# A decoder layer on one core: stack loads by parts, one ScalarE table for log and exp, later fills, merged copies, new step sequences

**Profiler page.** One profiled execution on the slowest core, in us unless ns is written; L12 is line 12 of the kernel. 1 busy time (PEld: TensorE's weight loads), 2 busy tenths in 40 slices (PEclk: granted clock), 3 DMA queues, 4 the chain that ended last, 5 costly groups with the idle time before them and its releaser, 6 DMA issues.

```text
span 476.8 us, 7948 instructions
## 1 busy us (share of the span) xinstructions
PE 397.8 (83%) x2916; PEld 286.3 (60%) x2916; DVE 288.8 (61%) x791; ACT 204.5 (43%) x317; POOL 112.4 (24%) x135
## 2 busy tenths in 40 slices
PE   1968986587888988987688899999788899888996
PEld 1745665233566765645535776687554588766884
DVE  1386655704669864156616977778424668942875
ACT  1352156474244474575495762114388311034110
POOL 6024233410244130243600045330200142000100
PEclk9979997979898999999899999999899999999999
DMA  8910401703055013023760004540310018000000
GB/s 286 421 39 2 78 12 34 121 2 67 1 114 107 1 45 71 1 52 73 138 128 1 14 13 77 112 88 1 82 22 2 23 34 164 2 25 1 1 23 22
DMA packets 20789, 29.81 MB, mean 63 GB/s; under 512 B 2384, under 2 KB 18064, under 8 KB 19088
## 3 DMA queue, kind: packets, MB, share of 16 engines
q1 hardware_dynamic: 20752, 29.31, 26.1%
HBM read 21.86 MB, written 7.34 MB: 61 GB/s over the span
## 4 chain that ended last, share of the span: by engine, by line
PE 56%; DVE 21%; issue 9%; ACT 9%; POOL 5%; DMA 0%; SPq 0%; DVEq 0%; ACTq 0%; POOLq 0%
PE pair L812 6%; DVE conv L1135 6%; PE outs L648 5%; PE pair L828 4%; PE last_bank L812 4%; PE pair L629 3%; ACT probs L947 3%; PE pair L575 2%; DVE fmx L1340 2%; PE last_bank L488 2%; PE pair L488 2%; PE pair L719 2%; ACT probs L967 1%; PE pair L527 1%; PE pair L556 1%
## 5 line engine op out<-in xcount | busy, mean ns | idle before, releaser
L947 ACT ACTIVATE probs<-pair 128x1024 f32<-128x1024 f32 x64 | 61.2, 1027 | 20.0 <-PE pair L629 19.5
L812 PE MATMUL pair<-hT,w_experts 128*128 128x256 f32 x168 | 40.6, 390 | 0.0
L648 PE MATMUL outs<-probs,xvals 128*32 128x256 f32 x512 | 36.0, 401 | 2.1 <-ACT probs L947 2.1
L1495 POOL TENSOR_SCALAR rstd<-mv 128x2 f32<-128x2 f32 x16 | 3.7, 231 | 135.9 <-DVE mv L1078 79.8
L812 PEld LDWEIGHTS pair<-hT,w_experts 128*128 128x128 f32 x168 | 32.3, 194 | 4.6
L967 ACT ACTIVATE probs<-pair 128x768 f32<-128x768 f32 x32 | 24.2, 810 | 22.5 <-PE pair L748 22.5
L1340 DVE TENSOR_REDUCE fmx<-pair 128x4 f32<-128x1024 f32 (+1 forms) x24 | 28.2, 1218 | 8.4 <-PE pair L721 8.3
L488 PE MATMUL pair<-xnT,w_w_in 128*128 128x256 f32 x120 | 31.0, 411 | 0.0
L1135 DVE SCALAR_TENSOR_TENSOR conv<-pair,w_mixer,conv 128x255 f32<-128x255 f32 (+2 forms) x66 | 28.1, 475 | 3.5 <-ACT conv L883 2.7
L1541 POOL TENSOR_TENSOR R<-w_shape,dA 128x1024 f32<-128x1024 f32 x8 | 15.2, 1897 | 60.2 <-DVE dA L1123 41.2
L629 PE MATMUL pair<-stack_xq,stack_xk 48*128 48x256 bf16 x256 | 22.8, 283 | 7.0 <-ACT probs L947 3.7
(11 more groups left out here) (299 smaller groups left out, 908.2 us busy)
## 6 DMA issues: line engine op xcount, KB each, us to landing
w_experts<-pack_experts SPq DMA_DIRECT2D x1, 3072.0 KB, 16.0
scratch_xk<-parts_xk SPq DMA_DIRECT2D x12, 128.0 KB, 1.9
stack_xk<-scratch_xk SPq DMA_DIRECT2D x8, 192.0 KB
scratch_xq<-parts_xq SPq DMA_DIRECT2D x12, 128.0 KB, 1.8
stack_xq<-scratch_xq SPq DMA_DIRECT2D x8, 192.0 KB
scratch_fk<-parts_xk SPq DMA_DIRECT2D x12, 128.0 KB, 1.8
stack_fk<-scratch_fk SPq DMA_DIRECT2D x4, 384.0 KB, 4.9
scratch_fq<-parts_xq SPq DMA_DIRECT2D x12, 128.0 KB, 5.0
```

Source lines behind the costliest of these rows:

```text
L648: last = mm(o[32 * j:32 * j + 32, :], xvals[b][:, kt, head, :], probs(f"x{n}", b, j // 2)[:, j % 2, kt * SEQ:(kt + 1) * SEQ], start=i == 0 ...
L812: last = mm(work(f"e{e}", b, 0)[:, g * SEQ:(g + 1) * SEQ], gate_up[:, e, k, g, :], hT[b][:, k, :], start=k == 0, stop=k == KD - 1)
L947: run(probs(f"x{n}", b, i)[:, :, :].rearrange("p a n -> p (a n)"), pair(f"x{n}", b, i)[:, :], ACT.Exp, scale=float(XD) ** -0.5).then_inc(s ...
```

**Old kernel.**

| | before |
|---|---|
| median of 3 runs | 477.49 us (475.63 to 482.93) |
| the profiled execution | 478.63 us, span 476.8 us |
| granted TensorE clock, mean | 0.964 |
| TensorE (PE) busy | 397.8 us, 83% of the span |
| VectorE (DVE) busy | 288.8 us, 61% |
| ScalarE (ACT) busy | 204.5 us, 43% |
| GpSimd (POOL) busy | 112.4 us, 24% |
| chain that ended last | PE 56%, DVE 21%, issue 9%, ACT 9%, POOL 5%, DMA 0% |

**Task.**

```python
def rmsnorm_heads(t):                                    # queries and keys of the cross attention, per head
    return t * rsqrt(mean(t * t, axis=-1) + 1e-6)

x = x + mixer(layernorm(x))                              # W_in, causal conv, SiLU, state space scan, gated norm, W_out
q, k, v = rmsnorm_heads(q(layernorm(x))), rmsnorm_heads(k(ctx)), v(ctx)
x = x + softmax(q @ k.T / sqrt(8)) @ v                   # 32 heads
y = layernorm(x)
h = y + causal_attention(rmsnorm(y) * ln1) @ o_w         # latent projections, rotary halves, 16 heads
x = x + h + shared_expert(g(h)) + top2_of_7_experts(g(h))
```

**Patch.** The orders of all five engines are new strings. The other parts:

- Causal attention's stacks are read one part at a time: the first rounded part is written at step `fk_f` or `fq_f`, and each part is read back as soon as it is written, to its one, two or three groups of rows. Six reads take the place of three. The cross attention's stacks are read when two parts are there, and the groups that need the third come last. `parts` may be overwritten when the stack is read, not when the parts are written.
- ScalarE loads its function tables by hand: one set for log and exp, loaded after the Square of a head normalisation, and one with tanh.
- POOL's fills of the stacks and value tiles stand after the first batch's first rstd and after `dt_abs`.
- TensorE runs 12 bf16 products of a zeroed tile at its start.
- Copies that were made per token tile and per four heads are made in one instruction each.

```diff
+WARM = 12
-    "parts_k": {"xk_f": [("xk_to_dram", 48, 47, "xk_m")], "fk_f": [("fk_to_dram", 48, 47, "fk_m")]},
+    "parts_k": {"xk_f": [("xk_stack", 96, 95, "xk_m")], "fk_f": [("fk_stack", 96, 95, "fk_m")]},
...
-            def split(kind, b, stack_tile, used):
...
-                sync.wait_ge(s[f"{kind}_to_dram"], 16 * 3 * (b + 1))
...
-                for n, base in ((3, 0), (2, 3), (1, 5)):
...
+            def cross_split(kind, b):
+                d, stack_tile = dram[b][KIND[kind]], xstack[kind][b]
+                for g in range(2):
+                    sync.wait_ge(s[f"{kind}_rounded"], 2 * b + g + 1)
+                    part_out(kind, b, g, f"{kind}_to_dram")
+                sync.wait_ge(s[f"{kind}_diffs"], 2 * b + 2)
+                part_out(kind, b, 2, f"{kind}_last")
+                sync.wait_ge(s[f"{kind}_to_dram"], 16 * 2 * (b + 1))
                 if b >= NST:
+                    sync.wait_ge(s["xs_ps"], 16 * (b - NST + 1))
+                for n, base in ((2, 3), (1, 5), (3, 0)):
+                    if n == 3:
+                        sync.wait_ge(s[f"{kind}_last"], 16 * (b + 1))
...
+            ROWS = {"fk": ((0, 3, 5), (1, 4), (2,)), "fq": ((2, 4, 5), (1, 3), (0,))}
+            def part_in(kind, b, g):
+                sync.wait_ge(s[f"{kind}_part{g}"], 16 * (b + 1))
+                if b >= NST:
+                    sync.wait_ge(s["fs_ps"], 8 * (b - NST + 1))
+                else:
                     sync.wait_ge(s["pool_init"], NST)
+                for n in ROWS[kind][g]:
+                    sync.dma_start(fstack[kind][b][AD * n:AD * (n + 1), :, :],
+                                   dram[b][KIND[kind]][g].rearrange("a (d q) t -> (a d) q t", d=AR))\
+                        .then_inc(s[f"{kind}_stack"], 16)
+            def hi_out(kind, b):
+                sync.wait_ge(s[f"{kind}_rounded"], 2 * b + 1)
+                part_out(kind, b, 0, f"{kind}_part0")
+            def keys(b):
+                sync.wait_ge(s["fk_rounded"], 2 * b + 2)
+                part_out("fk", b, 1, "fk_part1")
+                part_in("fk", b, 0)
+            def queries(b):
+                sync.wait_ge(s["fq_rounded"], 2 * b + 2)
+                part_out("fq", b, 1, "fq_part1")
+                for kind in ("fk", "fq"):
+                    sync.wait_ge(s[f"{kind}_diffs"], 2 * b + 2)
+                    part_out(kind, b, 2, f"{kind}_part2")
+                part_in("fq", b, 0)
+                for g in (1, 2):
+                    for kind in ("fk", "fq"):
+                        part_in(kind, b, g)
...
+            pe.wait_ge(s["dve_chain"], 1)
+            idle = sg[0][:, :].bitcast(BF16)
+            for _ in range(WARM):
+                mm(outs_ps[:, :], idle[:, 0:P], idle[:, :], start=True, stop=True)
...
+            def functions(name):
+                if table[0] != name:
+                    nc.scalar.preload_act_table_set(name)
+                    table[0] = name
...
             def dt(b):
+                functions("natural_log_exp_and_others")
...
             def xbc_gate(b):
+                functions("exp_and_others")
...
             def heads_p(kind, b):
...
                 run(full[kind][:, :], work(f"{kind}_p", b)[:, :], ACT.Square).then_inc(s[f"{kind}_sq"], 1)
+                functions("natural_log_exp_and_others")
...
             def expert(b, e):
                 n = NE * b + e
+                functions("exp_and_others")
...
-                for t in range(T):
-                    for i in range(3):
...
-                            last = vec.tensor_copy(
-                                xvals[b][:, t, 4 * n:4 * n + 4, 9 * i:9 * i + XD],
...
+                for i in range(3):
+                    last = vec.tensor_copy(quads[:, :, i::3, :, 9 * i:9 * i + XD], dims[:, :, i::3, :, :])
...
+            def fills():
+                pool.wait_ge(s["rstd0"], 1)
+                pool.wait_ge(s["dt_abs"], 1)
...
             def ln(i, b):
                 pool.wait_ge(s[f"mv{i}"], b + 1)
                 inv_sqrt(rstd[b][:, i, :], mv[b][:, i, :, 1]).then_inc(s[f"rstd{i}"], 1)
+                if b == 0 and i == 0:
+                    fills()
```

More of the change, by code:

```diff
@@ L79 @@
     "PE": (
[L80 to L83, removed]
+        "000010000aaa00a0000000a020a110b10110b01010030b011b10b101101100000000100200110000000c221221b2012c"
@@ L84 @@
+        "2102000122021c0c20101210020c02001201011212111212112112d2122012c1012011101303121d20032220222d2211"
+        "11121dd131303231111232133310122122233311022d3213330320132230023232323320322220022312132333133123"
+        "3133332132313333313111212332121222333333323223333333333232323233333233333333"
     ),
     "ACT": (
-        "000a00010a0a10a000200010000000a0b11b0011100a1bb0111b011112100000000000100b000021000021022221c122"
-        "2c0131c2001020121c00021021002000000212201212201c11111210211132211110d1032d201d11222212222c212022"
@@ L88 @@
-        "11d3211330313112121113103313212333d332123333210302231d020122233330222221221222233031320033133333"
-        "1233212133333333121111332112133232323332233233323333333223233333332233333333"
+        "000000010aaa000020a01000000103a0b11010001b010b1111bb001011100a200000010010000000201021220122111c"
+        "00220bc20212c0010021220c002010012c11021121121210121212102120d21112310011301c20120d11222222111221"
+        "d1dd131332303211d1012123321122203123223113213331301303320302233322022332223022232132333003213331"
@@ L90 @@
+        "3233233331112333311111312321223332333332232233233333333223323233233333333333"
     ),
     "DVE": (
[L92 to L95, removed]
+        "a0000000a0a01a00a00000010b20a1010200001bb0100001101b111010111b00000001001002301000020102212b2211"
@@ L96 @@
+        "00112c1cc01020220020c0120120011002c02121211121221211201211200122031003c11101d122220d1032d2222122"
+        "0111d111d131323313132110222113222331223213013d33130320123233030232322323220312230212201323333213"
+        "3333331132332123333131312121121233233332323223333333332333232323333233333333"
     ),
     "POOL": (
-        "0000000000000aa01a110a100000b11a11b000000000111101a1b100bb200001000001200200021b002122001c102010"
-        "22210120112c210022122221001c000120000002011211113111cc0d21d2201c2112d210101222111232221213301311"
@@ L100 @@
-        "02323d23232332203332013dd32232112312303111312133112312210320111030331222102323332333223113333323"
-        "2133230323333022231211121132111333333333332333233333223222223333232233333333"
+        "0000000aaa00aa0000001000002000000b00b1110111b110bb00a000100001120111b0121000010003120212022011c1"
+        "12c11002110022c221221c212002101231c11101121302121021022122000d020012020001110212213dd130222d3223"
+        "d322013133233003211122311102c2112211131331132311123020200222222131113133122332122320233333333333"
@@ L102 @@
+        "333333331222231023301113113331d323332323333332333322333322222222333333333333"
     ),
     "SP": (
[L104 to L107, removed]
+        "a000010000aa0a0a00a00000000000000000110bb0b0b0000000000000101b0101023110112121110101011b2011121c"
@@ L108 @@
+        "1110200021210220220c212cc21222c222212222200211111211111112010111000cd01001222032d103dd2222322223"
+        "0131121221121112d113133330323132203230331330333223332130d221030002202132333333332333333333333113"
+        "2202231111212113131121211133122223333223322231222223233333323333333333333333"
     ),
@@ L123 @@
 WORK = {
-    "l1b": [("xnT", 1, 0, "l1c")], "dta": [("dt_raw", 1, 0, "dta")],
+    "l1b": [("xnT", 1, 0, "l1c")], "dta": [("dt_abs", 1, 0, "dta")],
     **{f"inx{i}": [("taps", 6, 2 * i + 1, f"inx{i}")] for i in range(3)},
@@ L129 @@
     "ob": [("gate_ms", 1, 0, "ob"), ("x1", 1, 0, "ob")],
-    "ctx": [("ctxT", 1, 0, "ctx")], "xk_p": [("xk_full", 1, 0, "xk_f")], "xk_s": [("xk_ln", 1, 0, "xk_s")],
+    "ctx": [("ctxT", 1, 0, "ctx")], "xk_p": [("xk_full", 1, 0, "xk_f")], "xk_s": [("xk_rs", 1, 0, "xk_s")],
     "xv": [("xv", 1, 0, "xv")],
-    "l2b": [("xnT2", 1, 0, "l2c")], "xq_p": [("xq_full", 1, 0, "xq_f")], "xq_s": [("xq_ln", 1, 0, "xq_s")],
+    "l2b": [("xnT2", 1, 0, "l2c")], "xq_p": [("xq_full", 1, 0, "xq_f")], "xq_s": [("xq_rs", 1, 0, "xq_s")],
     **{f"xb{n}": [("xo", 3, n, f"xb{n}")] for n in range(3)},
@@ L161 @@
     "full_q": {"xq_p": [("xq_diffs", 2, 1, "xq_m")], "pb": [("fq_diffs", 2, 1, "fq_m")]},
-    "parts_k": {"xk_f": [("xk_to_dram", 48, 47, "xk_m")], "fk_f": [("fk_to_dram", 48, 47, "fk_m")]},
-    "parts_q": {"xq_f": [("xq_to_dram", 48, 47, "xq_m")], "fq_f": [("fq_to_dram", 48, 47, "fq_m")]},
+    "parts_k": {"xk_f": [("xk_stack", 96, 95, "xk_m")], "fk_f": [("fk_stack", 96, 95, "fk_m")]},
+    "parts_q": {"xq_f": [("xq_stack", 96, 95, "xq_m")], "fq_f": [("fq_stack", 96, 95, "fq_m")]},
 }
@@ L396, in ctx, with part_out @@
                     sync.dma_start(ctx_t[b + 1][:], c_d[b + 1]).then_inc(s["ctx_in"], 16)
-            def split(kind, b, stack_tile, used):
+            def part_out(kind, b, g, done):
                 d = dram[b][KIND[kind]]
[L401 to L408, removed]
```

(120 more changed lines are left out.)

**Estimate beforehand.** TensorE as a whole bounds the kernel, its order set by short chains between engines; only its 79 us idle can be won. Savings of 6 + 2.7 + 3 + 1 = 12.7 us take 477.49 to about 465 us, range 454 to 480.

**Outcome.** New time over old: 0.9618, so faster.

The changed kernel takes 458.44 us (median of 4 runs, 456.98 to 463.56) against 476.81 us of the kernel before (with a fourth run added to the three above): a ratio of 0.9618, 95% interval 0.9562 to 0.9673, or 18.4 us less. Times here are medians of all runs of a kernel, while ratios leave out the runs that took over 1.5% longer than the fastest of their kernel, so a ratio need not be the quotient of two medians. The profiled execution took 463.56 us, the slowest of the four; its granted clock was 0.952 on average, and that of the others 0.958 to 0.966.

A forecast was written before the change was run, and what follows sets the result against it.

The forecast's parts named there:

- Tables: Head normalisations on ScalarE: one table for Ln and Exp removes 18 us of loads, 6 us of them on the path.
- The start: POOL's buffer fills moved behind the first rstd, for which xn waited 3.75 us: about 2.7 us saved.
- Merged copies: VectorE: 64 value copies become 12, 24 reciprocals become 12; 5 us of its time, 3 us on the path.
- Stack loads and sequences: Stack loads begun with the first part, plus the new sequences: 1 us together, since DMA was 0% of the chain.
- The way to the other side: New sequences and six smaller stack loads on one in-order queue add some 4 us of waits per batch before scores: 481 us.
- Idle products: TensorE before 7 us: they give nothing, since the granted clock of the first 12 us was already 1.00.

The follow-up runs named there:

- The small parts: Table set, later fills with the idle products, and merged copies, with the sequences and stack loads of the kernel before: 475.24 us, ratio 0.9872 to the kernel before.

**Why the prediction was right, and where its terms were not.**

The forecast was 465 us (454 to 480), faster by more than 2%; 458.44 us is inside the range and 18.4 us are gained where 12.7 were forecast. The direction held, but the sum was put together wrongly: what was booked as 1 us carried most of the gain, and the parts booked at 11.7 us brought about 6. That the total still fell inside the range is luck, two errors in opposite directions, and no sign that the mechanism was understood.

The main cause of the measured outcome is the new step sequences together with the stack loads by parts. With these two and none of the other parts the kernel took 467.85 us, a ratio of 0.9739: 2.6 of the 3.8 points, about 12.5 us (about 10 us among executions at the same granted clock, 0.967 to 0.968). The sequences alone do not do it: with them alone the ratio was 0.9972, and TensorE's unattributed wait at the first scores rose from 2.4 to 11.5 us. With the loads by parts under the same sequences 0.4 us of it is left, and the 11.1 us that went are the size of the gain in time (2.3 points, 11 us). What the loads would do alone was not measured. With the old stack loads put back in the changed kernel, and nothing else, it took 466.65 us, 1.2 points or some 6 us more.

- **Tables, forecast 6 us on the path.** The loads between Ln and Exp are gone; two Lns still start right behind a load. With the automatic loads put back alone the kernel took 463.46 us, a ratio 0.2 points or 1 us higher, within the noise. That is not the loads' fixed worth: when the stack loads were put back too, the ratio rose to 0.9901, 1.7 points above the 0.9734 with the stack loads alone. The table loads stand at the head of the chain normalisation, split, stack, scores, and lengthened it by 1.4 us in the third batch's query normalisation (the first of the two hid behind a wait of 1.22 us for TensorE). The traces fit early stack loads that leave enough slack at its end to hide this, and late ones that do not: the waits at the first scores rose from 8.9 to 12.6 us. These 3.7 us are about half of the 1.7 points; where the rest arose was not traced. I counted a term by its own duration and a guess of what is hidden; it depends on another part of the same change. The Trainium skill's page "ScalarE: Activation LUTs", section "What ACT_TABLE_LOAD costs", gives 1283 ns for the load and 1380 ns of drain on top for a switch. The first agrees with every row here; of the second no row shows anything: with both the table and the stack loads put back, an Ln ending at 206.64 us is followed by the load at 206.66 and the Exp at 207.95.
- **The start, forecast 2.7 us.** Right in the trace, and not contradicted by the time. The first normalised tile began 2.49 us earlier, and with the fills put back at the front and the idle products taken out the kernel took 461.75 us, 0.4 points or 2 us more, with intervals that overlap.
- **Merged copies, forecast 3 us.** VectorE's value copies fell from 6.6 to 3.2 us, but with all copies cut as before the kernel took 457.63 us, a ratio of 0.9594 against 0.9618. VectorE was busy 61% of the span, and the shorter copies did not shorten the kernel.
- **Stack loads and sequences, forecast 1 us together, because DMA was 0% of the chain of waits.** This is the step that failed. The chain is that of the old sequences, under which TensorE waited only 2.4 us for stacks; it cannot show what a new order will run into. And a wait for a stack can appear in it as "issue" instead of DMA: in the kernel before, 1.62 us just before the first cross scores do, while in the changed kernel the chain names a stack's transfer for 7.66 us. Together, sequences and loads were worth 12.5 us.
- **The way to the other side** named new waits before the scores, some 4 us in each batch, as a result of the new sequences and the six smaller reads on one queue. The waits before the scores were the right place: with the new sequences and the old loads they sum to 11.5 us over the four batches. But the reads by parts cure them instead of causing them. In the last batch the causal stacks' last read was issued by 385.86 us by parts and by 391.24 us with the old loads.
- **Idle products, forecast nothing.** Right in the outcome (462.11 us without them, 0.9634 against 0.9618, within the intervals), but the reason given, a granted clock of 1.00 in the first 12 us, does not hold, as the last section shows.

The small parts together are worth 1.3 points under the old sequences (475.24 us with them alone) and 1.2 points on top of the new sequences and loads, 6 us each time, where the forecast had 11.7 (6 + 2.7 + 3). Put back one at a time they changed the ratio by 0.2, -0.2 and 0.4 points; what the rest of the 1.2 comes from was not separated.

**What to carry to other kernels.**

A new order of steps and an earlier transfer can be one change, as here: the order decides where the slack lies, and the transfer whether the consumer can stand there. The chain of waits of the old order did not show the waits of the new one, so follow each resource that the moved step consumes and ask when it will arrive. And the worth of a shortened step on such a chain is not its duration: undone alone, the tables cost 1 us; undone where the stack loads were late too, they cost 8 us (1.7 points).

**What was not expected of the hardware.**

**The granted clock column read 1.00 while TensorE ran at half its rate.** In the kernel without idle products the window of 8 to 16 us, and two groups of eight equal products of its timeline:

```profile
8.00:16.00 8.00, 5.88 (x17) 4.98 (x18) 0.44 (x3) 2.42 (x5) 3.88 (x2) 1.00 1.05 396
```

```profile
12.00 3.78 PE L525 MATMUL last_bank<-xnT,w_w_in 128*128 128x256 f32 x8 [0.56 <-DVE sp L1156]
...
249.24 1.94 PE L525 MATMUL last_bank<-xnT,w_w_in 128*128 128x256 f32 x8
```

The same eight products took 3.78 us early and 1.94 us late: 1.2 against 2.4 GHz by their durations, with 1.00 granted on the page. The Trainium skill's page "TensorE: Matmul & The Clock Gate", section "What's actually happening", calls the throttled level the default that activity releases; the durations agree with it, the column at the start of a run does not. So the 12 products did something: the first four transposes after them took 0.63 us, against 1.09 us without them (both times by the timeline). But TensorE then stood 1.26 us for the input weights' transfer, and the next eight small products took 1.88 us with or without the idle ones. In the changed kernel the column did show the lower level in these microseconds:

```profile
8.00:16.00 8.00, 6.46 (x21) 5.54 (x22) 0.43 (x3) 2.83 (x6) 4.46 (x2) 0.57 1.06 396
```

So a column of 1.00 in one kernel and 0.57 in the other went with the same 3.78 us for the same eight products. The 16 products after them took 3.67 us with the idle products and 4.18 without. Half a microsecond is all that warming TensorE ahead of a wait for data gave there, too little to show in the kernel's time.
